# The input terms of a state-space scan: all 32 steps on TensorE, and two products moved to GpSimd

**Trace summary.** One profiled execution on the slowest core, in us unless ns is written; L12 is line 12 of the kernel. 1 busy time (PEld: TensorE's weight loads), 2 busy tenths in 40 slices (PEclk: granted clock), 3 DMA queues, 4 the chain that ended last, 5 costly groups with the idle time before them and its releaser, 6 DMA issues.

```text
span 89.1 us, 1141 instructions; the slowest of 8 cores (86.5 to 89.1 us)
## 1 busy us (share of the span) xinstructions
PE 69.6 (78%) x335; PEld 48.3 (54%) x335; DVE 64.3 (72%) x111; ACT 60.0 (67%) x126; POOL 47.9 (54%) x69
## 2 busy tenths in 40 slices
PE   4269999998999757929998778898794969598700
PEld 4156885466658435828886458665591824143400
DVE  1015256177999999999999999997999118829460
ACT  4063346699999693999989999999881057063200
POOL 2018300003999396863869999999999402201020
PEclk9999999999999999999999999999999999999985
DMA  0889995000589992000000000000000000000001
GB/s 15 242 140 292 302 294 220 4 4 3 85 305 334 265 389 100 7 0 0 0 0 0 4 0 7 0 0 0 0 0 0 0 0 0 0 0 0 0 0 59
DMA packets 3213, 6.84 MB, mean 77 GB/s; under 512 B 500, under 2 KB 1928, under 8 KB 2952
## 3 DMA queue, kind: packets, MB, share of 16 engines
q1 hardware_dynamic: 3064, 6.65, 24.9%
q10 hardware_dynamic: 144, 0.13, 0.5%
HBM read 6.64 MB, written 0.14 MB: 76 GB/s over the span
## 4 chain that ended last, share of the span: by engine, by line
PE 25%; POOL 19%; issue 18%; ACT 15%; DVE 14%; DMA 5%; POOLq 1%; DVEq 0%; ACTq 0%
POOL hc L874 15%; ACT decay L721 7%; PE bank L324 7%; DVE h L1024 5%; DMA win<-in_win 5%; PE bank L457 3%; PE bank L354 2%; PE bank L477 2%; POOL ub L862 2%; PE bank L341 2%; ACT L771 1%; ACT L768 1%; ACT L765 1%; ACT dt L660 1%; PE bank L363 1%
## 5 line engine op out<-in xcount | busy, mean ns | idle before, releaser
L874 POOL TENSOR_TENSOR hc<-h,Cb 128x256 f32<-128x256 f32 x31 | 27.1, 893 | 4.7 <-DVE h L1024 4.4
L1024 DVE TENSOR_TENSOR_SCAN h<-decay,bank 128x512 f32<-128x512 f32 x25 | 29.2, 1200 | 0.5 <-PE bank L457 0.5
L721 ACT ACTIVATE decay<-dt,negA 128x255 f32<-128x255 f32 x64 | 28.1, 499 | 0.0
L457 PE MATMUL bank<-diag_B,uT 128*128 128x256 f32 x100 | 25.8, 384 | 0.6 <-issue 0.3
L457 PEld LDWEIGHTS bank<-diag_B,uT 128*128 128x128 f32 x100 | 17.3, 190 | 3.7 <-DVE diag_B L967 0.7
L477 PE MATMUL bank<-ident,hc 128*128 128x128 f32 x64 | 12.6, 283 | 5.3 <-POOL hc L874 5.3
L477 PEld LDWEIGHTS bank<-ident,hc 128*128 128x128 f32 x64 | 7.7, 141 | 11.0 <-POOL hc L874 9.7
L835 POOL TENSOR_TENSOR diag_B<-ident,Bt 128x512 f32<-128x512 f32 x5 | 5.0, 1043 | 11.8 <-DVE diag_B L967 11.8
L1024 DVE TENSOR_TENSOR_SCAN h<-decay,ub 128x512 f32<-128x512 f32 x7 | 10.0, 1434 | 0.5 <-POOL ub L862 0.5
L862 POOL TENSOR_TENSOR ub<-u,Bb 128x512 f32<-128x512 f32 x7 | 8.9, 1278 | 1.5 <-DMA Bb<-b_rows 1.5
L324 PE MATMUL bank<-xT,win 128*128 128x256 f32 x16 | 6.6, 596 | 2.4 <-DMA win<-in_win 2.4
(11 more groups left out here) (135 smaller groups left out, 105.8 us busy)
## 6 DMA issues: line engine op xcount, KB each, us to landing
w1f<-in_w SPq DMA_DIRECT2D x1, 1024.0 KB, 9.8
w2f<-in_w SPq DMA_DIRECT2D x1, 1024.0 KB, 12.0
Cb<-c_rows SPq DMA_DIRECT2D x1, 768.0 KB, 7.5
wing<-in_wing SPq DMA_DIRECT2D x1, 512.0 KB, 8.3
Bb<-b_rows SPq DMA_DIRECT2D x1, 512.0 KB, 9.9
win<-in_win SPq DMA_DIRECT2D x3, 128.0 KB, 5.9
woutT<-in_woutT SPq DMA_DIRECT2D x1, 384.0 KB, 11.0
xT<-in_xT SPq DMA_DIRECT2D x1, 256.0 KB, 4.2
```

The lines of the kernel that those rows point to most:

```text
L457: mm = nc.tensor.matmul(inputs(step).rearrange("p (j t) -> p j t", j=2)[:, :, half * M:(half + 1) * M], uT[:, c, half, :], diag_B[:, half, ...
L721: a = nc.scalar.activation(decay[:, step % DECAY_RING, j, 1:T], dt[:, c, 1:T], ACT.Exp, scale=negA[:, i:i + 1])
L874: nc.gpsimd.tensor_tensor(hc[:, step % HC_RING, :, :], h[:, step % H_RING, :, M:T], Cb[:, n:n + 2, :], ALU.mult).then_inc(hc_ready, 1)
L1024: nc.vector.tensor_tensor_scan(h[:, step % H_RING, :, :].rearrange("p j t -> p (j t)"), decay[:, step % DECAY_RING, :, :].rearrange("p j t ...
```

**Old kernel.**

| | before |
|---|---|
| measured time, median of 3 (lowest to highest) | 91.59 us (90.87 to 91.76) |
| the profiled execution: time, span | 90.94 us, 89.1 us |
| spans of the 8 cores | 86.5 to 89.1 us |
| first scan starts | 21.95 us |
| step 10's scan starts | 39.41 us |
| GpSimd's last product with C ends | 69.16 us |
| the last chunk's z (VectorE) starts | 71.43 us |

**Task.**

```python
dt = softplus(einsum('blr,dr->bld', dt_in, Wdt) + bdt)   # transposed to [b, d, l]
A  = -exp(A_log)                                          # [512, 16]
dA  = exp(A[None, :, None, :] * dt[:, :, :, None])        # decay
dBu = (dt[:, :, :, None] * Bm[:, None, :, :]) * hs[:, :, :, None]   # input terms
h_t = dA_t * h_{t-1} + dBu_t                              # over the 256 tokens
y_t = sum_n h_t[:, n] * C_t[n]
```

**Modification.** The terms of all 32 steps are TensorE's. GpSimd makes the diagonals of pair 7 (pairs 2 to 7 instead of 2 to 6), and the products u of chunks 2 and 3 in its slots 6 and 7, which VectorE made in its slots 6 and 7. The store of B's rows and their broadcast leave the DMA queue. The transposes of uT2 stand in TensorE's slot 9 instead of 8, ScalarE's read of uT2 in slot 13 instead of 10, and the four pieces of the sum of |w2| in ScalarE's slots 9 to 12 instead of 10 to 13.

```diff
-POOL_PAIRS = (3, 7)
-POOL_STEPS = [step for step in range(POOL_PAIRS[0] + 1, STEPS) if step % PAIRS in POOL_PAIRS]
-PE_STEPS = [step for step in range(STEPS) if step not in POOL_STEPS]
...
-PE_AT = {"vG": STEPS + 1, "v": STEPS + 2, "gate": 3, "uT": {6: 1, 8: 2}, "qk": 9, "wsum1": 10, "energy": 11, "zT": {15: 0, 24: 1, 28: 2},
+PE_AT = {"vG": STEPS + 1, "v": STEPS + 2, "gate": 3, "uT": {6: 1, 9: 2}, "qk": 9, "wsum1": 10, "energy": 11, "zT": {15: 0, 24: 1, 28: 2},
...
-ACT_AT = {"gate": 6, "dt": 4, "uT": {7: 1, 10: 2}, "zT": {16: 0, 25: 1, 29: 2}, "ex": 17, "attT": 23,
-          "w2_abs": {10: 0, 11: 1, 12: 2, 13: 3}, "scale": ({14: 0, 15: 1, 18: 2, 20: 3}, {24: 0, 26: 1, 27: 2, 28: 3}),
+ACT_AT = {"gate": 6, "dt": 4, "uT": {7: 1, 13: 2}, "zT": {16: 0, 25: 1, 29: 2}, "ex": 17, "attT": 23,
+          "w2_abs": {9: 0, 10: 1, 11: 2, 12: 3}, "scale": ({14: 0, 15: 1, 18: 2, 20: 3}, {24: 0, 26: 1, 27: 2, 28: 3}),
...
-DVE_AT = {"u": {5: 1, 6: 2, 7: 3}, ...
+DVE_AT = {"u": {5: 1}, ...
...
-POOL_LEAD = 3
-POOL_AT = {"att": 16, "G": 22}
+POOL_AT = {"u": {6: 2, 7: 3}, "att": 16, "G": 22}
 LOW_PAIRS = 2
-HIGH_PAIRS = 7
+HIGH_PAIRS = PAIRS
...
-            return banks[(PE_STEPS.index(step) + 1) % RING][:, :]
+            return banks[(step + 1) % RING][:, :]
...
-            for i, pair in enumerate(POOL_PAIRS):
-                sp.dma_start(b_d[i, :, :], bc[B_ROW + 2 * pair:B_ROW + 2 * pair + 2, :]).then_inc(B_stored, 16)
...
-            sp.wait_ge(B_stored, 16 * len(POOL_PAIRS))
-            sp.dma_start(Bb[:, :, :, :].rearrange("p i j t -> p (i j t)"),
-                         b_d.rearrange("i j t -> (i j t)").partition_broadcast(P)).then_inc(B_loaded, 16)
...
-                turn = PE_STEPS.index(step)
-                if turn >= RING:
-                    pe.wait_ge(h_ready, PE_STEPS[turn - RING] + 1)
+                if step >= RING:
+                    pe.wait_ge(h_ready, step - RING + 1)
...
-                if s in PE_STEPS:
+                if s < STEPS:
                     input_terms(s)
...
-            def input_terms(step):
-                ...
-                nc.gpsimd.tensor_tensor(ub[:, turn % 2, :, :], u[:, c, :].unsqueeze(1).to_broadcast([P, 2, T]),
-                                        Bb[:, POOL_PAIRS.index(n // 2), :, :], ALU.mult).then_inc(ub_ready, 1)
+            def dt_times_hs(c):
+
+                wait_read(pool, f"dt{min(c, 2)}")
+                nc.gpsimd.tensor_tensor(u[:, c, :], dt[:, c, :], hs[:, c, :], ALU.mult).then_inc(u_ready[c], 1)
...
-                if s + POOL_LEAD in POOL_STEPS:
-                    input_terms(s + POOL_LEAD)
+                if s in POOL_AT["u"]:
+                    dt_times_hs(POOL_AT["u"][s])
...
-                if step in PE_STEPS:
-                    dve.wait_ge(input_ready, PE_STEPS.index(step) + 1)
-                    terms = inputs(step)
-                else:
-                    turn = POOL_STEPS.index(step)
-                    dve.wait_ge(ub_ready, turn + 1)
-                    terms = ub[:, turn % 2, :, :].rearrange("p j t -> p (j t)")
+                dve.wait_ge(input_ready, step + 1)
```

More of the change, by code:

```diff
@@ L83 @@
 SLOTS = range(0, STEPS + LAG_Y)
-PE_AT = {"vG": STEPS + 1, "v": STEPS + 2, "gate": 3, "uT": {6: 1, 8: 2}, "qk": 9, "wsum1": 10, "energy": 11, "zT": {15: 0, 24: 1, 28: 2},
+PE_AT = {"vG": STEPS + 1, "v": STEPS + 2, "gate": 3, "uT": {6: 1, 9: 2}, "qk": 9, "wsum1": 10, "energy": 11, "zT": {15: 0, 24: 1, 28: 2},
          "wsum2": 17, "add_z": {20: 0, 26: 1, 30: 2}, "attT": 21, "wg": 31}
-ACT_AT = {"gate": 6, "dt": 4, "uT": {7: 1, 10: 2}, "zT": {16: 0, 25: 1, 29: 2}, "ex": 17, "attT": 23,
-          "w2_abs": {10: 0, 11: 1, 12: 2, 13: 3}, "scale": ({14: 0, 15: 1, 18: 2, 20: 3}, {24: 0, 26: 1, 27: 2, 28: 3}),
+ACT_AT = {"gate": 6, "dt": 4, "uT": {7: 1, 13: 2}, "zT": {16: 0, 25: 1, 29: 2}, "ex": 17, "attT": 23,
+          "w2_abs": {9: 0, 10: 1, 11: 2, 12: 3}, "scale": ({14: 0, 15: 1, 18: 2, 20: 3}, {24: 0, 26: 1, 27: 2, 28: 3}),
           "sign": ({16: 0, 19: 1, 21: 2, 22: 3}, {30: 0, STEPS: 1})}
-DVE_AT = {"u": {5: 1, 6: 2, 7: 3}, "w1_abs": {1: 0, 2: 1, 3: 2, 4: 3}, "g2": 8, "qk": 10, "w1_mean": 11, "energy": 12, "z": {12: 0, 20: 1, 27: 2},
+DVE_AT = {"u": {5: 1}, "w1_abs": {1: 0, 2: 1, 3: 2, 4: 3}, "g2": 8, "qk": 10, "w1_mean": 11, "energy": 12, "z": {12: 0, 20: 1, 27: 2},
           "ssum": 16, "w2_mean": 18, "vT": STEPS - 1}
-POOL_LEAD = 3
-POOL_AT = {"att": 16, "G": 22}
+POOL_AT = {"u": {6: 2, 7: 3}, "att": 16, "G": 22}
 LOW_PAIRS = 2
-HIGH_PAIRS = 7
+HIGH_PAIRS = PAIRS
 PIECES = 4
@@ L102, in decoder_layer @@
 def decoder_layer(nc, xT_d, win_d, vec_d, ident_d, wx_d, wing_d, wbc_d, wdt_d, ctxT_d, wqk_d, wnat_d, woutT_d,
-                  w1_d, w2_d, c_d, b_d, out_d):
+                  w1_d, w2_d, c_d, out_d):
     with ExitStack() as ctx:
@@ L125, in decoder_layer @@
         wout2 = sb("wout2", [P, 2, H])
-        Bb = sb("Bb", [P, len(POOL_PAIRS), 2, T])
-        ub = sb("ub", [P, 2, 2, T])
         vT = sb("vT", [P, HK, M])
@@ L216, in decoder_layer @@
             sem("C_stored"), sem("C_loaded"), sem("C_rest_loaded"), sem("out_stored"))
-        B_stored, B_loaded, ub_ready = sem("B_stored"), sem("B_loaded"), sem("ub_ready")
         taps_done = {c: sem(f"taps_done{c}") for c in TAPS}
@@ L450, in input_terms @@
                     wait_read(pe, f"uT{c}")
-                turn = PE_STEPS.index(step)
-                if turn >= RING:
-                    pe.wait_ge(h_ready, PE_STEPS[turn - RING] + 1)
+                if step >= RING:
+                    pe.wait_ge(h_ready, step - RING + 1)
                 else:
-                    wait_read(pe, ("bcT", "uT0", "conv3", "xdt")[turn])
+                    wait_read(pe, ("bcT", "uT0", "conv3", "xdt")[step])
                 for half in range(2):
@@ L851, in add_identity @@
                 a.then_inc(G_ready, 1)
-            def input_terms(step):
-                c, n = chunk(step)
-                turn = POOL_STEPS.index(step)
[L857 to L861, removed]
-                nc.gpsimd.tensor_tensor(ub[:, turn % 2, :, :], u[:, c, :].unsqueeze(1).to_broadcast([P, 2, T]),
-                                        Bb[:, POOL_PAIRS.index(n // 2), :, :], ALU.mult).then_inc(ub_ready, 1)
+            def dt_times_hs(c):
+                wait_read(pool, f"dt{min(c, 2)}")
+                nc.gpsimd.tensor_tensor(u[:, c, :], dt[:, c, :], hs[:, c, :], ALU.mult).then_inc(u_ready[c], 1)
             def apply_c(step):
@@ L1024, in scan_states @@
                 nc.vector.tensor_tensor_scan(h[:, step % H_RING, :, :].rearrange("p j t -> p (j t)"),
-                                             decay[:, step % DECAY_RING, :, :].rearrange("p j t -> p (j t)"), terms,
+                                             decay[:, step % DECAY_RING, :, :].rearrange("p j t -> p (j t)"), inputs(step),
                                              0.0, ALU.mult, ALU.add).then_inc(h_ready, 1)
@@ L1195 @@
     args.append(nc.dram_tensor("c_rows", (N, M), F32, kind="Internal").ap())
-    args.append(nc.dram_tensor("b_rows", (len(POOL_PAIRS), 2, T), F32, kind="Internal").ap())
     args.append(nc.dram_tensor("out_y", (M, H), F32, kind="ExternalOutput").ap())
```

**Effect.**

| | before | changed |
|---|---|---|
| median (lowest to highest), 4 runs each | 91.23 us (90.73 to 91.76) | 93.77 us (92.79 to 94.10) |
| spans of the 8 cores in the profiled execution | 86.5 to 89.1 us | 90.1 to 91.9 us |
| scan of step 10 starts | 39.41 us | 43.13 us |
| z of the last chunk starts | 71.43 us | 74.29 us |

What follows compares the result with a forecast made beforehand. The prediction took VectorE and TensorE, both nearly full in the scan loop, as the bound; the 1.6 us delay, about as much given back, TensorE's half-microsecond lead and 1 us of stalls summed to +0.5 us: 92.1 us, range 90.0 to 94.3.

Steps and rivals of the forecast that it cites:

- the wait and its size: Before query and key: uT2's read ends near 39.2 us, TensorE idles from about 34.7, step 10's scan is 1.6 us behind.
- the savings: In the scan loop: seven scans at 1.200 instead of 1.434 us and two products u off VectorE, 3.1 us.
- The condition for a faster kernel: ScalarE reaches the read of uT2 early, so VectorE's 3.1 us stay: 88.6 us; faster by over 1% given 0.22.
- the balance: From step 10: six cheaper scans (1.4 us) and GpSimd's shorter tail give back about as much as the 1.6 us delay.
- the forecast half a microsecond: Whole kernel: the net of all terms, +0.5 us.
- 1 us of stalls: Loop after step 10: stalls between two full engines, estimated at 1 us, use up TensorE's half-microsecond lead.
- the forecast end of TensorE's work: End of the loop: some 31 us of work from 40.1, ending near 70.9 us at best.
- the sum: Whole kernel: savings, added TensorE work, the moved wait and stalls net to +0.5 us.
- the slower way: w2 lands late, uT2's read slips to 41 us, TensorE's lost time is paid whole: 94.2 us; slower given 0.40.
- seven more steps on TensorE: In the scan loop: seven added steps at 0.86 us, 6.0 us, on an engine with 8.5 us free from 20 to 70 us.

**Why the time came out slower, and where the prediction missed.**

**The main cause** of the slowdown, 93.77 us against 91.23, is ScalarE's read of uT2, put behind the pieces of w2's sum. Query and key share a PSUM bank with uT2, so TensorE, which runs in order, stood still for 4.00 us; the granted clock fell to 0.50 in that stretch and stayed there for about 7 us. Four kernels, compared by the start of the last chunk's z, the first work behind the scan loop, show the shares. The slowest core's times are given, and the median of the eight cores of the same execution:

| what differs | z, slowest core | difference | z, median core | difference |
|---|---|---|---|---|
| kernel before | 71.43 us | | 69.88 us | |
| all terms on TensorE, the read where it was | 68.39 us | -3.04 | 67.32 us | -2.56 |
| and the read late, TensorE kept busy by matmuls that nobody uses | 71.29 us | +2.90 | 70.44 us | +3.12 |
| and TensorE idle in that stretch: the change | 74.29 us | +3.00 | 73.04 us | +2.60 |

The last difference is the slow clock's, and what the traces differ in by themselves. In the chain, from query and key to the end of step 11's terms, it is 6.11 us (39.34 to 45.45) against 3.49 us (38.96 to 42.45) at full clock, 2.6 us. In measured times the three kernels stand to the one before as 0.972, 1.006 and 1.026. That puts the clock's part at about 1.8 us, or 0.5 to 3.1 us between the far ends of the last two intervals; the last ratio is to a kernel before that took 91.23 us on another occasion, the first two to one that took 90.35 us.

**Right: the wait and its size.** The prediction had the read end near 39.2 us, TensorE idle from 34.7 us, and the scan of step 10 near 41.0. The read ended at 39.20 us, TensorE waited from 35.34 to 39.34, and with TensorE kept busy, so at full clock, that scan started at 40.96 us. (Four pieces with decays from 32.9 us are 38.6; what follows in the trace is the copy of 0.57 us and not one more step of decays, which would have given 39.4.)

**Right: the savings.** VectorE's scans take 1203 ns in all 32 steps, where seven took 1434 ns, and with the read put back the kernel took 87.65 us against 90.35: 2.7 us, for 3.1 us of VectorE's time reckoned. The condition for a faster kernel was the right one. But the chain that ended last was TensorE's there, so that 2.7 is near 3.1 does not show that VectorE's time set it.

**Right at full clock only: the balance.** The prediction had the delay at step 10 given back by the cheaper loop and the shorter tail of GpSimd, "about as much" as 1.6 us. From the scan of step 10 to the last z the kernel before needed 32.02 us. All terms on TensorE at full clock needed 30.33 us, so 1.69 us came back; with the change it was 31.16 us, since part of that stretch ran at the low clock. With the late read and TensorE kept busy the time was 0.6% over before, and the forecast half a microsecond is 0.5%. That closeness is partly luck: the forecast counted 1 us of stalls, but TensorE was busy 30.25 us of the 30.30 from 41.0 to 71.3 us, and z stood at 71.29 us, where the forecast end of TensorE's work, 70.9 us, and the stalls make 71.9. (31 us of work from 40.1 end at 71.1, not 70.9; and GpSimd's last product with C ended at 70.01 us before, while 69.16 is where the chain leaves GpSimd.)

**Wrong: the sum had no term for the clock.** It took query and key, the terms of the next steps and the sums at the durations of before. An idle engine was counted as lost time alone. But query and key took 2.05 us and the terms of steps 10 and 11 1.71 and 1.70 us, where with TensorE kept busy they took 1.10, 0.86 and 0.97 us. That mis-sized the step from the late read to step 10's scan: 43.13 us instead of 41.0. The forecast of half a microsecond did not hold: the slowdown was 2.4 us by the ratio. That the measured 93.77 us lies within the range, and near the 94.2 us named for the slower way, is luck: that way, for which no working is given, was w2 landing late and the read slipping to 41 us, but ScalarE did not wait for w2 and the read ended at 39.20 us. The Trainium skill, "TensorE: Matmul & The Clock Gate", section on what is actually happening, names two clocks of TensorE, 1.2 GHz when idle and 2.4 GHz when busy. The traces agree: 0.50 from 38.5 to 45.0 us and 1.00 from 45.5 to 74.3 us, with values between only in the stretches that hold a switch, and no fall where the idle time was filled.

**Not the cause: seven more steps on TensorE.** Its row is full from 45 us on, and reads like the bottleneck. With the same 32 steps and the read in its old place the kernel is 2.8% faster than before. With only the late read and none of the added steps it took 95.70 us against 90.35, 5.9% more. The fullness matters in one way: what was lost before 45 us is not caught up, since TensorE was busy 28.75 of 28.80 us behind it.

**What to carry to other kernels.**

When an instruction is moved to a later slot on one engine, look for who waits for the buffer that it frees, not only for who reads what it writes: here uT2 was first needed in step 16, but the bank that holds it was wanted in TensorE's slot 9. An idle stretch of TensorE can be priced twice, once as waiting (here 2.9 us) and once as the matmuls that run at half clock after it (here about 1.8 us in measured times, 2.6 to 3.0 us in the traces), so read the granted clock by stretches beside the waits. A full row after a stall shows that time is not made up, not why it was lost; put the suspected wait back alone before blaming the load.

**What the runs showed of the hardware.**

The clock did not fall in every idle stretch: before, on the slowest core, TensorE stood still from 38.0 to 39.6 us and the clock stayed at 1.00. With the change TensorE stood still from 35.34 us on, and the clock fell between 38.0 and 38.5. It was back between 45.0 and 45.5 us, after TensorE had worked since 39.34. With the change all eight cores show such a fall in the scan loop. With the read put back, or with TensorE kept busy, none does. In the kernel before, one core of the eight does, at 0.50 from 34.0 to 37.4 us.

```profile
38.00:39.60 1.60, 0.00 (x0) 0.00 (x0) 1.60 (x4) 1.60 (x6) 1.36 (x2) 1.00 0.00 0
```

GpSimd's products with C took 893 ns on average before and 734 ns with the change, though nothing in them was changed. Before, seven scans read both operands from SBUF (h from decay and GpSimd's terms) and took 1434 ns; now every scan reads its terms from PSUM. The means hide distinct groups. Of the 31 products before, 23 took about 0.73 us, three about 0.91 us, and five 1.56 to 1.66 us. Each of the five started while one of those seven scans ran, and ended 0.52 to 0.53 us after it; with the change no product took more than 0.92 us. Of the seven scans, the five that began during a product with C took 1.33 to 1.75 us, and the other two 1.20 and 1.22 us, no more than a scan from a bank. So what such a scan cost more looks like waiting, on both engines, and not like slower reading. The Trainium skill, "SBUF — State Buffer", section on the two separate sides, says that VectorE with two inputs in SBUF and GpSimd reading SBUF exclude each other for a whole instruction. The single durations agree with that; no run here changed only where the operands lie.
